# A selective scan on four engines: B's rows made a turn ahead, sums three turns late, masks through ScalarE's queue, delta in PSUM

### What is the reference?

```python
h_ln  = layernorm(x)
xd    = h_ln @ W_xproj.T                      # (b, l, 64 + 16 + 16): delta input, B, C
delta = softplus(xd[..., :64] @ W_dt.T + b_dt)
h[l]  = exp(delta * A) * h[l-1] + delta * B * h_ln    # per channel, per state n
y     = sum_n(h * C) + D * h_ln
x     = x + y
z     = layernorm(x)
e     = argmax(z @ router_w.T); p = max(softmax(z @ router_w.T))
x     = x + p * (z @ (ternary(weight) * scale * expert_masks[e]).T)
```

### What does the change do?

TensorE makes B's rows for turn k+1 at the head of turn k instead of those of turn k, and sums the product of turn k-3 instead of k-2; the transpose of a mask moves from the head of its turn to the end. The mask loads move from SyncE's queue, where they stood behind the C rows, to ScalarE's, and each is issued as soon as the mask four before it has been transposed. For softplus quarters 2 to 7 ScalarE writes the logarithm into PSUM, VectorE makes delta in place there and u from it, and ScalarE copies delta to SBUF one turn later.

```diff
@@ -150,6 +150,7 @@
         b_ps = [bank[:, 4 - 2 * n:6 - 2 * n, :].rearrange("p c n -> p (c n)") for n in range(2)]
         w_ps = bank[:, 7, :]
         r_ps = bank[:, 6, :]
+        delta_ps = r_ps
         rw_ps, rw_mid_ps = r_ps[:, 0:DH * E], r_ps[:, DH * E:2 * DH * E]
         mask_ps = w_ps[:, 0:DH * D // 2].bitcast(bf16)
 
@@ -188,6 +189,7 @@
         s_exp = sem("softplus_exp_ready")
         s_soft = sem("log1p_ready")
         s_delta = sem("delta_ready")
+        s_dsb = sem("delta_evacuated")
         s_u = sem("u_ready")
         s_diag = sem("diag_ready")
         s_pick = sem("pick_ready")
@@ -246,6 +248,7 @@
         EARLY, LATE = 3, 4
         lanes = slice(R, 96)
         PROMPT = 2
+        LAG = 3
         POOLED = TB - 4
         Q4 = TB // 4
         x1_bank = (4, 5, 2, 3, 5, 2, 3, 0)
@@ -277,6 +280,7 @@
 
         SOFT_AT = {1: 2, 4: 3, 11: 4, 13: 5, 15: 6, 17: 7}
         DELTA_AT = {2: 2, 5: 3, 12: 4, 14: 5, 16: 6, 18: 7}
+        COPY_AT = {k + 1: m for k, m in DELTA_AT.items()}
         PROJECT_AT = {7: 0, 9: 1}
         HIGH_AT = {8: 0, 10: 1}
         MIDDLE_AT = {11: 0, 13: 1}
@@ -315,12 +319,6 @@
                 if k >= masks_done:
                     sp.wait_ge(s_mps, E - 2 + 2 * (i % 2))
                 sp.dma_start(b_buffer(k), bc_rows[b, n, :].partition_broadcast(P)).then_inc(s_bload[i % 2], 16)
-
-            def load_mask(e):
-                if e >= 4:
-                    sp.wait_ge(s_mps, e - 3)
-                sp.dma_start(mask_sb[:, e % 4, :, :], masks[e:e + 1, :, :].rearrange("e (h p) i -> p (e h) i", p=P)
-                             ).then_inc(s_mask[e % 4], 16)
 
             def write_zeros(blk):
                 sp.dma_start(xs[blk * P:(blk + 1) * P, :], zero).then_inc(s_zeroed, 16)
@@ -347,12 +345,6 @@
                     write_zeros(2 * k + 1)
                 if k == N - 4:
                     write_bc(1)
-                e = k - MASK_FROM + 8
-                if 0 <= e < 4:
-                    load_mask(e)
-                e = k - MASK_FROM + 3
-                if 4 <= e < E:
-                    load_mask(e)
 
             xs_v = xs.rearrange("(g t p) c -> g p t c", t=4, p=P)
             sp.wait_ge(s_scat, 16 * TB)
@@ -494,12 +486,20 @@
                 act.wait_ge(s_z, m + 1)
                 if m >= 4:
                     act.wait_ge(s_delta, m - 3)
+                if m > 2:
+                    act.wait_ge(s_u, m)
                 act.activation(zb[:, m % 4, :], src, ACT.Identity, bias=bias)
                 act.activation(soft[:, m % 4, :], src, ACT.Abs, bias=bias).then_inc(s_abs, 1)
                 act.wait_ge(s_abs, m + 1)
                 act.activation(soft[:, m % 4, :], soft[:, m % 4, :], ACT.Exp, scale=-1.0).then_inc(s_exp, 1)
                 act.wait_ge(s_exp, m + 1)
-                act.activation(soft[:, m % 4, :], soft[:, m % 4, :], ACT.Ln, bias=1.0).then_inc(s_soft, 1)
+                act.activation(soft[:, m % 4, :] if m < 2 else delta_ps, soft[:, m % 4, :], ACT.Ln, bias=1.0).then_inc(s_soft, 1)
+
+            def delta_out(m):
+                dh, c = m // 2 % DH, m % 2
+                cols = slice(m // 4 * L + c * HC, m // 4 * L + (c + 1) * HC)
+                act.wait_ge(s_u, m + 1)
+                act.activation(delta[:, dh, cols], delta_ps, ACT.Copy).then_inc(s_dsb, 1)
 
             def bc_move(c, part):
 
@@ -525,9 +525,15 @@
             for q in range(DH * LH):
                 xnT_out(1, q, bank[:, xn_bank[q], :])
 
+            def load_mask(e):
+                act.dma_start(mask_sb[:, e % 4, :, :], masks[e:e + 1, :, :].rearrange("e (h p) i -> p (e h) i", p=P)
+                              ).then_inc(s_mask[e % 4], 16)
+
             def mask_out(e):
 
                 act.wait_ge(s_mps, e + 1)
+                if e + 4 < E:
+                    load_mask(e + 4)
                 if e == E - 4:
                     act.wait_ge(s_zeroed, 16 * BLOCKS)
                 act.activation(wT[:, e, :, :].rearrange("p h o -> p (h o)"), mask_ps, ACT.Copy).then_inc(s_wt, 1)
@@ -554,15 +560,20 @@
             decay(0)
             for k in range(TURNS):
                 if k + 1 == N:
-                    act.wait_ge(s_delta, 4)
+                    act.wait_ge(s_dsb, 2)
                 if k + 1 == 2 * N:
-                    act.wait_ge(s_delta, B * DH * LH)
+                    act.wait_ge(s_dsb, B * DH * LH - 2)
                 if k + 1 < TURNS:
                     decay(k + 1)
+                if k in COPY_AT:
+                    delta_out(COPY_AT[k])
+                if k == MASK_FROM - 12:
+                    for e in range(4):
+                        load_mask(e)
+                if k >= N and k % N == LAG - 1:
+                    y_out(k // N - 1)
                 if 0 <= k - MASK_FROM < E:
                     mask_out(k - MASK_FROM)
-                if k >= N and k % N == 2:
-                    y_out(k // N - 1)
                 if k in SOFT_AT:
                     soft_part(SOFT_AT[k], w_ps)
                 if k in PROJECT_AT:
@@ -726,9 +737,10 @@
                 b, dh, c = m // 4, m // 2 % DH, m % 2
                 cols = slice(b * L + c * HC, b * L + (c + 1) * HC)
                 dve.wait_ge(s_soft, m + 1)
-                dve.scalar_tensor_tensor(delta[:, dh, cols], zb[:, m % 4, :], 0.0, soft[:, m % 4, :], ALU.max, ALU.add).then_inc(s_delta, 1)
+                to = delta[:, dh, cols] if m < 2 else delta_ps
+                dve.scalar_tensor_tensor(to, zb[:, m % 4, :], 0.0, soft[:, m % 4, :] if m < 2 else to, ALU.max, ALU.add).then_inc(s_delta, 1)
                 dve.wait_ge(s_delta, m + 1)
-                dve.tensor_tensor(u[:, dh, cols], delta[:, dh, cols], xnT[:, dh, cols], ALU.mult).then_inc(s_u, 1)
+                dve.tensor_tensor(u[:, dh, cols], to, xnT[:, dh, cols], ALU.mult).then_inc(s_u, 1)
 
             x_wait = True
             norm_stats(slice(0, LB))
@@ -1032,22 +1044,22 @@
 
             for k in range(TURNS):
                 g, n = k // N, k % N
-                if k == 2 * N:
+                if k + 1 == 2 * N:
                     pe.wait_ge(s_bc3, LH + 4)
-                if k and k not in pool_turns:
-                    b_rows(k)
-                if 0 <= k - MASK_FROM < E:
-                    turn_mask(k - MASK_FROM, k % 4, 16 * ((k - MASK_FROM) // 4 + 1))
-                if k >= N and n == 2:
+                if k + 1 < TURNS and k + 1 not in pool_turns:
+                    b_rows(k + 1)
+                if k >= N and n == LAG:
                     pe.wait_ge(s_yT, g)
-                if k >= 2:
-                    sums(k - 2, (k - 2) % RING, first=(n == 2), last=(n == 1))
+                if k >= LAG:
+                    sums(k - LAG, (k - LAG) % RING, first=(n == LAG), last=(n == LAG - 1))
                 if RING <= n < RING + LB:
                     skip_and_residual(g, n - RING)
                 if k == 1:
                     pe.wait_ge(s_xnsb, 2 * DH * LH)
                 prepare(k)
                 if k == ROUTER_AT:
+                    pe.wait_ge(s_dsb, B * DH * LH - 2)
+                    pe.wait_ge(s_u, B * DH * LH)
                     for dh in range(DH):
                         mm = pe.transpose(rw_ps[:, E * dh:E * dh + E], rw_nat[:, dh * P:(dh + 1) * P], ident[0:E, 0:E])
                     mm.then_inc(s_wps, 1)
@@ -1073,6 +1085,8 @@
                     pe.wait_ge(s_wt, E)
                     pe.wait_ge(s_yT, GROUPS - 1)
                     logits(1, HALF_LOGITS_AT[k], 0, first=(HALF_LOGITS_AT[k] == 0))
+                if 0 <= k - MASK_FROM < E:
+                    turn_mask(k - MASK_FROM, k % 4, 16 * ((k - MASK_FROM) // 4 + 1))
 
             def turn_x1(r):
                 for t in range(2):
@@ -1082,7 +1096,8 @@
                                           yT[:, blk // LB, dh, (blk % LB) * P:(blk % LB + 1) * P], ident)
                 mm.then_inc(s_yps, 1)
 
-            sums(TURNS - 2, (TURNS - 2) % RING)
+            for k in range(TURNS - LAG, TURNS - 1):
+                sums(k, k % RING)
             pe.wait_ge(s_scan, TURNS - 1)
             turn_x1(0)
             turn_x1(1)
```

### What did one profiled run look like?

One profiled execution on the slowest core, in us unless ns is written; L12 is line 12 of the kernel. 1 busy time (PEld: TensorE's weight loads), 2 busy tenths in 40 slices (PEclk: granted clock), 3 DMA queues, 4 the chain that ended last, 5 costly groups with the idle time before them and its releaser, 6 DMA issues.

```text
span 400.2 us, 3838 instructions
## 1 busy us (share of the span) xinstructions
PE 266.1 (66%) x1187; PEld 144.8 (36%) x1188; DVE 312.5 (78%) x368; ACT 155.8 (39%) x210; POOL 273.5 (68%) x153
## 2 busy tenths in 40 slices
PE   0765897867597976777888776887910009778770
PEld 0431353412144532233454333443700005666650
DVE  2899999999998878949688975989798881445451
ACT  1477233471835544434444442332471302222210
POOL 0566878967678897768978769898247560555553
PEclk9985889985978999989999998998965558996965
DMA  8235999999954687884978775561003339775100
GB/s 263 60 118 233 286 295 276 315 306 269 320 183 141 223 297 247 271 270 158 279 261 273 229 239 153 187 234 59 1 0 129 149 144 341 248 242 175 52 2 0
DMA packets 36499, 79.32 MB, mean 198 GB/s; under 512 B 5043, under 2 KB 15805, under 8 KB 36480
## 3 DMA queue, kind: packets, MB, share of 16 engines
q1 hardware_dynamic: 32592, 72.07, 56.8%
q0 software_dynamic: 2816, 6.32, 4.2%
q10 hardware_dynamic: 1072, 0.70, 0.6%
HBM read 64.07 MB, written 17.09 MB: 203 GB/s over the span
## 4 chain that ended last, share of the span: by engine, by line
DVE 36%; PE 25%; issue 15%; DMA 13%; POOL 4%; ACT 3%; another core or an unknown queue 1%; SPq 1%; POOLq 0%; ACTq 0%; DVEq 0%
DMA mask_sb<-_L_ffn_expert_masks_dram 11%; DVE xs_sb L761 10%; PE bank L1013 10%; DVE bank L756 8%; PE bank L1147 7%; DVE wT L885 3%; POOL xs_sb L403 2%; DVE rows L729 2%; PE bank L981 2%; DMA x_sb<-in_L_attn_x_dram 2%; PE bank L1130 2%; POOL out_dram L454 1%; DVE st L781 1%; DVE xn L691 1%
## 5 line engine op out<-in xcount | busy, mean ns | idle before, releaser
L403 POOL TENSOR_TENSOR xs_sb<-xs_sb,cb 128x1024 f32<-128x1024 f32 x64 | 152.9, 2402 | 41.0 <-DVE xs_sb L761 28.4
L1013 PE MATMUL bank<-xs_sb,cst 128*128 128x512 f32 x256 | 138.2, 667 | 33.5 <-POOL xs_sb L403 25.6
L761 DVE TENSOR_TENSOR_SCAN xs_sb<-dA,bank 128x1024 f32<-128x1024 f32 x44 | 100.6, 2287 | 1.5
L1013 PEld LDWEIGHTS bank<-xs_sb,cst 128*128 128x128 f32 x256 | 48.9, 207 | 81.1 <-issue 35.4
L756 DVE TENSOR_TENSOR bank<-bank,rows 128x1024 f32<-128x1024 f32 x44 | 53.7, 1221 | 27.2 <-PE bank L981 26.9
L454 POOL DMA_INDIRECT out_dram<-cb,to_token x32 | 31.9, 996 | 35.1 <-DVE cb L904 28.4
L545 ACT ACTIVATE bank<-rows,a_neg 128x1024 f32<-128x1024 f32 x20 | 22.4, 1118 | 69.9 <-DVE xs_sb L761 69.9
L545 ACT ACTIVATE dA<-rows,a_neg 128x1024 f32<-128x1024 f32 x44 | 49.3, 1138 | 0.5 <-DVE rows L729 0.5
L395 POOL TENSOR_TENSOR xn<-xn,rows 128x1024 f32<-128x1024 f32 x16 | 38.9, 2434 | 5.5 <-DMA xn<-bc_rows 5.3
L1147 PE MATMUL bank<-wT,xn 128*128 x256 | 36.1, 299 | 9.3 <-issue 6.0
L645 ACT ACTIVATE xn<-bank 128x1024 f16<-128x1024 f16 x16 | 15.9, 1022 | 54.5 <-PE bank L1130 33.4
(11 more groups left out here) (136 smaller groups left out, 331.3 us busy)
## 6 DMA issues: line engine op xcount, KB each, us to landing
cb<-bc_rows SPq DMA_DIRECT2D x64, 512.0 KB, 4.8
sorted_tokens<-wT SPq DMA_DIRECT2D x32, 257.0 KB, 7.6
xn<-bc_rows SPq DMA_DIRECT2D x16, 512.0 KB, 6.6
mask_sb<-_L_ffn_expert_masks_dram SPq DMA_DIRECT2D x32, 256.0 KB, 5.0
xs_sb<-sorted_tokens SPq DMA_DIRECT2D x7, 1028.0 KB
x_sb<-in_L_attn_x_dram SPq DMA_DIRECT2D x4, 512.0 KB, 7.7
mask_sb<-bc_rows SPq DMA_DIRECT2D x4, 512.0 KB, 5.2
xs_sb<-sorted_tokens SPq DMA_DIRECT2D x2, 514.0 KB, 3.8
```

Of the source, the lines that this page charges most:

```text
L403: pool.tensor_tensor(prod[:, j, :], h[:, j, :], cb[:, j, :], ALU.mult).then_inc(s_prod, 1)
L761: dve.tensor_tensor_scan(h[:, j, :], decays, bx, 0.0, ALU.mult, ALU.add).then_inc(s_scan, 1)
L1013: mm = pe.matmul(yacc[:, c * HC:(c + 1) * HC], ident, prod[:, j, c * HC:(c + 1) * HC], start=first, stop=last, skip_group_check=True)
```

### How long did it take before?

| What | Value |
|---|---|
| Median of 3 runs | 400.54 us (399.91 to 404.12) |
| Profiled execution, its own time | 402.0 us |
| Its span in the trace | 400.2 us |
| VectorE busy | 312.5 us (78%) |
| GpSimd busy | 273.5 us (68%) |
| TensorE matmuls busy | 266.1 us (66%) |
| ScalarE busy | 155.8 us (39%) |
| Mean granted TensorE clock | 0.857 of full speed |

### Faster or slower?

Run time went down by 9.0%.

| | before | after |
|---|---|---|
| Median | 401.69 us (10 runs, 399.91 to 407.32) | 365.99 us (10 runs, 364.56 to 367.50) |
| Ratio, 95% interval | | 0.9105 (0.907 to 0.914) |
| Profiled execution: own time, span | 402.0, 400.2 us | 367.55, 365.7 us |
| Last scan of a row from `dA` starts at | 279.5 us | 240.6 us |
| VectorE busy | 312.5 us (78%) | 297.3 us (81%) |

A forecast was written before the change was run, and what follows sets the result against it. VectorE and GpSimd were taken to set the pace of the scans. VectorE's 34 us saving, held to 29 by GpSimd at 93% busy, less about 6 for softplus waits, left some 22 us: 379 us, range 368 to 390.

The forecast's parts named there:

- TensorE's order and the masks cost VectorE some 22 of 26.9 us: Scans: masks issued earlier and put behind the sums, B's rows made earlier, remove 22 of VectorE's 26.9 us of waiting.
- the softplus steps give 12.5 us: Late softplus quarters on VectorE: delta in PSUM saves 9 us from five multiplications and 3.5 us from the additions.
- GpSimd caps the gain at 29 us: Scan stage: GpSimd's 196 us of work at 93% busy puts the stage at 211 us, 29 us off at best.
- ScalarE's softplus chain costs 6 us: Softplus, asked for after later TensorE work, holds ScalarE until u is made: 6 waits of about 1 us.
- The forecast's own ledger of VectorE: Scan stage: less waiting for B's rows and shorter softplus steps make VectorE's part about 34 us less.
- the two deductions: Scan stage: GpSimd's limit allows 29 us off at best, and ScalarE's softplus waits take 6, leaving some 22 us.
- sums three turns late could hold back GpSimd's buffers: Full TensorE delays GpSimd's four product buffers 0.5 us a turn, 30 us over 64 turns: about 408 us; slower 0.03.

### Why was the prediction wrong: it took off a wall that wasn't there?

**Main cause of the outcome.** In the scan stage VectorE is the engine that sets the time, and nearly all that its ledger lost came off: the idle time before the B multiplication went from 27.1 to 0.1 us, and the delta and u steps of softplus quarters 2 to 7 from 23.1 us (16.5 + 9.4 less 2.8 for the first two quarters) to 8.2. That is 27.0 + 14.9 = 41.9 us; against it stand 3.1 us of new waiting, nearly all for the B rows that GpSimd multiplies by u itself. The last scan starts 38.9 us earlier, 240.6 instead of 279.5 us. The kernel takes 365.99 us instead of 401.69. The steps of all eight quarters and the wait behind the scans in the kernel before, 20 to 290 us (busy, mean ns | idle before):

```profile
L731 DVE TENSOR_TENSOR rows<-rows,xnT 128x512 f32<-128x512 f32 x8 | 16.5, 2064 | 0.3
L729 DVE SCALAR_TENSOR_TENSOR rows<-wT 128x512 f32<-128x512 f32 x8 | 9.4, 1178 | 0.0
...
L781 DVE BATCH_NORM_STATS2 st<-rows 128x6 f32<-128x256 f32 x8 | 2.7, 415 | 1.7 <-ACT rows L594 1.7
```

The times below come from three sets of runs, in which the kernel before took 401.7 us (first and last row), 399.1 (both of these; two turns late) and 401.1 (the others); the ratios are each to its own set.

| Kernel | Time, us | Ratio to before | Last scan starts, us | VectorE's wait for B's rows, us |
|---|---|---|---|---|
| before | 401.7 | 1 | 279.5 | 26.9 |
| mask loads moved, alone | 390.8 | 0.975 | 267.9 | 16.5 |
| B's rows a turn ahead, alone | 384.0 | 0.956 | 259.3 | 5.1 |
| both of these | 381.0 | 0.955 | 257.0 | 4.8 |
| softplus in PSUM, alone | 389.0 | 0.967 | 264.7 | 26.9 |
| all but softplus in PSUM | 379.4 | 0.948 | 253.7 | at most 0.1 |
| all, with sums two turns late | 366.1 | 0.918 | 241.3 | 2.1 |
| the change | 366.0 | 0.911 | 240.6 | at most 0.1 |

**That TensorE's order and the masks cost VectorE some 22 of 26.9 us: right, and too low.** The 22 had no working behind it; all of the 26.9 went. The order is the larger part. With B's rows alone made a turn ahead, and the mask loads still behind the C rows in SyncE's queue, the wait fell to 5.1 us and the kernel took 384.0 us. With the mask loads alone moved it fell only to 16.5, since TensorE's wait for GpSimd's product grew from 25.6 to 36.3 us. So the chain of waits, in which the mask load was the longest piece, named a real wait but not the one whose removal pays most: when two waits stand one behind the other in an engine's program order, shortening one uncovers the other. Taking the urgent instruction out from behind both took most of both away.

**That the softplus steps give 12.5 us: mechanism right, the size a little low.** It was worked out from five quarters where six changed. With the sixth, the difference in the two traces is 14.9 us; the step in PSUM took 0.69 and 0.68 us where 0.65 was supposed. With softplus alone in PSUM the last scan came 14.8 us earlier and the kernel took 389.0 us; with it alone put back the kernel took 379.4 instead of 366.0.

**That GpSimd caps the gain at 29 us: this step failed.** The forecast took GpSimd's fullest early stretch, 18.56 of 20 us, as the most that it can do, and its 196 us of work at that rate as a floor of 211 us for the 240-us stage. The stage ended 38.9 us earlier, well under that floor. The 1.44 us missing in the stretch were not GpSimd's own limit: 1.08 of them were one wait for a scan of VectorE's. In the changed kernel the same stretch has 19.53 us and others 20.00. Over the 64 products its idle time before them fell from 41.0 to 7.5 us, while their busy time went only from 152.9 to 150.2. Had GpSimd been the wall, the longer softplus steps would have hidden under it; put back alone, they made the kernel 13.4 us slower (379.4 instead of 366.0). With the change both engines are full, VectorE 19.8 and GpSimd 20.0 of 20 us in several stretches; whether a further saving on VectorE would still come off whole was not tried.

**That ScalarE's softplus chain costs 6 us: this failed too.** In the changed kernel VectorE waited 0.3 us in all for ScalarE before delta's additions, and 0.2 us before a scan. The six waits of 1 us were never priced from a row: each softplus step starts on ScalarE a whole turn before VectorE asks for it.

The forecast's own ledger of VectorE said 34 us, and 34 off 400.5 would have been 366.5; the two deductions took it to 379. (Its additions are rounded loosely: 22 + 9 + 3.5 is 34.5, and 29 less 6 is 23.) That 366.5 is so near the measured 366.0 is in part luck: 41.9 us came off VectorE where 34 were expected, and 6.4 us of waits that the ledger didn't have came on, the 3.1 above and 3.3 behind the scans.

**That sums three turns late could hold back GpSimd's buffers: it did not happen.** GpSimd waited once for TensorE before a product, 1.4 us. The third turn also bought little: with sums two turns late the last scan came 0.7 us later, and the kernel took 366.1 us, a ratio of 0.918 in its set of runs against 0.911 (some 3 us).

**What the forecast left out: a wait behind the scans.** VectorE's wait for the first block behind the scans grew from 1.7 to 5.0 us. The end of the changed kernel's scans, in its timeline (start us, us, engine, line):

```profile
237.01 9.30 POOL L395 TENSOR_TENSOR xs_sb<-xs_sb,cb 128x1024 f32<-128x1024 f32 x4
...
240.56 2.29 DVE L773 TENSOR_TENSOR_SCAN xs_sb<-dA,bank 128x1024 f32<-128x1024 f32 x1
...
243.02 3.68 PE L1025 MATMUL bank<-xs_sb,cst 128*128 128x512 f32 x8
...
246.54 1.91 PE L1095 MATMUL bank<-cst,xn 128*128 128x128 f32 x16
...
247.89 2.72 DVE L793 BATCH_NORM_STATS2 st<-rows 128x6 f32<-128x256 f32 x8 [5.04 <-ACT rows L605]
```

VectorE is done at 242.85 us, but GpSimd, which runs its last four products without a gap, gives the last but one only about 244.0 (237.01 and three times 2.33). TensorE's program puts the sum of that product before the transposes, which start at 246.54. The wait is 4.2 to 5.3 us in all five kernels with B's rows made ahead, with sums two turns late or three, and 1.5 to 2.6 us in the three without. So it goes with a VectorE that no longer waits for TensorE and leaves the last products and sums behind it, and not with the lag. That is 3.3 us given back of the 38.9. The trace of the changed kernel was taken in an execution at the top of its range (367.55 us), so the time behind the scans isn't compared more finely.

### What carries over to other kernels?

Price a change first by the ledger of the engine that sets the pace, its idle time by releaser and its long steps. Take nothing off for a second engine because it is 93% busy: ask what it waited for in the missing 7%, and if it was the first engine, the room grows with the change. In an in-order queue, put what the pacing engine needs next ahead of everything that waits for somebody else; alone this took 17 us off here, and shortening one of those other waits alone 10. Where VectorE and GpSimd both work on SBUF, put one operand of VectorE's short steps in PSUM; here it cost ScalarE a copy of 0.59 us for each.

### What did the runs show of the hardware?

While one of VectorE and GpSimd runs a step with both inputs in SBUF, such a step of the other that starts later ends only shortly after it: the later one waits, inside its own duration. VectorE and GpSimd in the kernel before (start us, us, engine, line):

```profile
102.96 1.71 DVE L729 SCALAR_TENSOR_TENSOR rows<-wT 128x512 f32<-128x512 f32 x1
104.70 2.72 DVE L731 TENSOR_TENSOR rows<-rows,xnT 128x512 f32<-128x512 f32 x1
```

```profile
101.77 2.35 POOL L395 TENSOR_TENSOR xn<-xn,rows 128x1024 f32<-128x1024 f32 x1
104.09 2.79 POOL L403 TENSOR_TENSOR xs_sb<-xs_sb,cb 128x1024 f32<-128x1024 f32 x1
```

The u multiplication in the changed kernel, with one input in PSUM:

```profile
37.96 4.67 POOL L395 TENSOR_TENSOR xs_sb<-xs_sb,cb 128x1024 f32<-128x1024 f32 x2
...
40.62 0.69 DVE L743 TENSOR_TENSOR rows<-bank,xnT 128x512 f32<-128x512 f32 x1
```

In the kernel before, GpSimd's first product ends at 104.12 us. VectorE's addition starts inside it, takes 1.71 us instead of the 0.69 of the first quarters, which ran before GpSimd's first product, and ends at 104.67; the GpSimd product that it began in keeps its usual 2.35. GpSimd's next product starts at 104.09, while that addition still runs, and takes 2.79 us. VectorE's multiplication starts inside this one, at 104.70, takes 2.72 us instead of 0.69 and ends at 107.42, 0.54 behind the product's end at 106.88. So the softplus steps in SBUF cost GpSimd too, 0.44 us for a product that starts during one. In the changed kernel VectorE's step runs beside GpSimd's products and takes 0.69 us, and the two products keep 2.33 each. The Trainium skill's page "SBUF — State Buffer" (Who interferes with whom) says that a VectorE instruction with two SBUF inputs contends with a GpSimd instruction that reads SBUF, and that one with at most one SBUF input doesn't. The traces agree with both halves: 2.72 and 0.69 us. The same page of the Trainium skill (Summary: rules for kernel authors) also has the second one to start blocked until the first finishes. The trace agrees: the later one was lengthened each time, and the GpSimd product of 101.77, which came first, was not.
